# Attention stage rescheduled slot by slot, with other engines for the row sums, the division and the residual, and the expert numbers loaded five at a time

**Profile.** The page is one execution under the profiler, slowest core; times in us unless marked ns, Lnnn a source line. Parts: engine busy times, 40 slices in busy tenths (PEclk is TensorE's granted clock), DMA queues, the critical chain, the costliest instruction groups (busy, mean ns, idle before and its releaser), DMA issues.

```text
span 1166.9 us, 26687 instructions
## 1 busy us (share of the span) xinstructions
PE 801.7 (69%) x6926; PEld 634.7 (54%) x6927; DVE 821.5 (70%) x2811; ACT 564.8 (48%) x1004; POOL 532.2 (46%) x504
## 2 busy tenths in 40 slices
PE   3276776466999999924656665667573198888886
PEld 2265665363666666613555664556462066666664
DVE  6898888844888888834678777778655076666674
ACT  3356554203666666606766665665641044444442
POOL 0017666761777776741002231331133545656655
PEclk9778777657999999966887777876965599999998
DMA  9723342145443343325211330420011953333331
GB/s 290 241 83 124 135 147 83 51 143 133 96 90 82 89 91 85 69 91 199 108 73 49 135 111 37 146 74 5 34 39 39 307 122 92 88 92 85 92 85 35
DMA packets 157961, 121.69 MB, mean 104 GB/s; under 512 B 105344, under 2 KB 121614, under 8 KB 157896
## 3 DMA queue, kind: packets, MB, share of 16 engines
q1 hardware_dynamic: 139528, 83.26, 25.7%
q0 software_dynamic: 17216, 35.46, 9.0%
q10 hardware_dynamic: 1152, 2.23, 0.5%
HBM read 61.23 MB, written 47.04 MB: 93 GB/s over the span
## 4 chain that ended last, share of the span: by engine, by line
PE 42%; issue 15%; DVE 12%; ACT 7%; POOL 6%; DMA 3%; SPq 1%; ACTq 1%; DVEq 0%; POOLq 0%
PE ps L919 6%; PE ps L938 5%; PE ps L921 5%; PE ps L920 5%; PE ps L939 5%; PE ps L940 5%; POOL slots L536 4%; PE ps L1000 3%; PE ps L930 3%; PE ps L989 2%; DVE stage L1413 2%; PE ps L825 2%; ACT stage L736 1%; ACT eb L692 1%; DVE stage L1389 1%
## 5 line engine op out<-in xcount | busy, mean ns | idle before, releaser
L692 ACT ACTIVATE eb<-ps,cw 128x256 f32<-128x256 f32 (+1 forms) x392 | 205.8, 557 | 210.6 <-PE ps L921 192.5
L1342 DVE TENSOR_TENSOR adjF<-eb,adjI 128x512 f16<-128x512 f32 x274 | 191.7, 700 | 36.9 <-ACT adjI L696 28.8
L938 PE MATMUL ps<-wx,adjI 128*128 x1096 | 199.3, 220 | 0.7 <-DVE adjF L1342 0.6
L940 PE MATMUL ps<-wx,adjF 128*128 x1096 | 198.3, 219 | 0.0
L939 PE MATMUL ps<-wx,adjI 128*128 x1096 | 198.2, 219 | 0.0
L1341 DVE CAST adjI<-eb 128x512 f16<-128x512 f32 x235 | 109.1, 464 | 106.1 <-ACT eb L692 103.0
L919 PE MATMUL ps<-rows,wx 128*128 128x256 f16 (+1 forms) x392 | 126.5, 323 | 67.1 <-DMA rows<-slots 33.7
L989 PE MATMUL ps<-cw,stage 128*128 128x128 f32 x256 | 56.6, 360 | 120.4 <-DVE stage L1413 120.0
L938 PEld LDWEIGHTS ps<-wx,adjI 128*128 128x128 f16 x1096 | 107.2, 98 | 36.4 <-issue 22.1
L920 PE MATMUL ps<-rows,wx 128*128 128x256 f16 (+1 forms) x392 | 125.9, 321 | 0.0
L921 PE MATMUL ps<-rows,wx 128*128 128x256 f16 (+1 forms) x392 | 125.7, 321 | 0.0
(11 more groups left out here) (199 smaller groups left out, 1831.1 us busy)
## 6 DMA issues: line engine op xcount, KB each, us to landing
adjI<-in_adj_dram SPq DMA_DIRECT2D x32, 1024.0 KB, 5.4
eb<-ys SPq DMA_DIRECT2D x32, 256.0 KB, 5.0
adjI<-slots SPq DMA_DIRECT2D x59, 130.0 KB
slots<-padr POOLq DMA_DIRECT2D x16, 272.0 KB, 5.6
stage<-in_L_ffn_W_dram SPq DMA_DIRECT2D x3, 1024.0 KB, 9.1
slots<-padr SPq DMA_DIRECT2D x9, 288.0 KB, 2.5
slots<-padr ACTq DMA_DIRECT2D x8, 272.0 KB
rows<-slots SPq DMA_TRANSPOSE x98
```

The source lines that it names most:

```text
L692: last = nc.scalar.activation(place(l, hbuf(q), c), place(l, bank(q), c), ACT.Gelu, bias=bias, scale=1.0 / WS)
L938: nc.tensor.matmul(o, hhi[k][:, at:at + P], weight(l, e, own, 1, 0), start=False, stop=False)
L940: last = nc.tensor.matmul(o, hlo[k][:, at:at + P], weight(l, e, own, 1, 0), start=False, stop=(c == 3 and h == g // P - 1))
L1342: nc.vector.tensor_tensor(lo, hbuf(q), hi, ALU.subtract).then_inc(S["lo"], 1)
```

**Timings so far.**

- time, median of 3: 1170.28 us
- the profiled execution: its own time, its span: 1168.62 us, 1166.9 us
- busy over the span: PE, DVE, ACT, POOL: 801.7, 821.5, 564.8, 532.2 us
- attention, window 750 to 850 us, busy: PE, DVE, ACT, POOL: 67.15, 75.16, 60.37, 23.52 us
- experts 0, window 350 to 380 us, busy: PE: 29.35 of 30 us
- experts 1, window 980 to 1140 us, busy: PE, DVE, ACT, POOL: 134.23, 109.02, 69.05, 96.47 us of 160
- granted TensorE clock: 750 to 850 us, 980 to 1140 us: 0.76, 1.00

**Reference program.**

```python
x = x + gnn0(layernorm(x), adj)           # x: (16, 512, 128) f32, adj: (16, 512, 512)
x = x + ffn0(layernorm(x))                # top 2 of 8 experts, hidden 512, weighted by their probabilities
x = x + gat(layernorm(x), adj)            # attention over the graph, the stage that changes
x = x + ffn1(layernorm(x))                # top 2 of 8 experts, hidden 256, unweighted

def gat(h, adj, W, a):                    # per batch of 512 nodes
    Wh = h @ W.T; s1 = Wh @ a[:128]; s2 = Wh @ a[128:]
    e = leaky_relu(s1[:, :, None] + s2[:, None, :], 0.2)
    p = softmax(where(adj == 0, NEG_BIG, e), axis=-1)
    return elu(p @ Wh)
```

**Change tried.** Row sums come from the accumulator output of the maximum on VectorE in place of a column of ones in the product; the maximum becomes a `scalar_tensor_tensor`. The division moves from VectorE to ScalarE; VectorE keeps the reciprocal. The residual of experts 0 is added to x in SBUF by accumulating transfers that GpSimd issues, in place of transfers to a buffer and adds on VectorE. The parts of `body_c` are put into other slots on all engines, and the PSUM banks of the transposes are shared in another way. In the expert stages TensorE loads five groups' expert numbers at once from a table with another layout, the second bias is put between the matmuls of the next group, and experts 1 gets its first rounded half from a second activation on ScalarE as experts 0 did.

```diff
 # GpSimd
+            def combine(i, k):
+                for j in range(2):
+                    if k == 1:
+                        pool.wait_ge(C[f"k{j}"], 16 * (i + 1))
+                    b = 2 * i + j
+                    nc.gpsimd.dma_start(xbatch(b), ys[bass.ds(b * N + k * TOK, N), :].rearrange("(p t) d -> p (t d)", t=T),
+                                        accum_op=ALU.add).then_inc(C[f"{'ky'[k]}{j}"], 16)
             def body_c(i, o):
-                if has(i + 1):
-                    norm_power(i + 1)
+                if has(i + 2):
+                    combine(i + 2, 0)
+                    combine(i + 2, 1)
                 if has(i - 1):
                     route_power(i - 1)
                 if has(i - 2):
-                    scatter(1, i - 2, o)
+                    scatter(1, i - 2, o, 0, 6)
+                if has(i + 2):
+                    norm_power(i + 2)
+                if has(i - 2):
+                    scatter(1, i - 2, o, 6, TP)
...
+            for i in range(2):
+                for k in range(K):
+                    combine(i, k)
             norm_power(0)
+            norm_power(1)
 # ScalarE
+            def divide(b, j, t):
+                if t == 0:
+                    wait(act, C["add"], b - 1)
+                wait_alone(act, (C["rec"], 4 * b + t + 1), (C["av"], 4 * b + t + 1))
+                rec = rowb[j][:, 5 * T + t:5 * T + t + 1]
+                nc.scalar.activation(hpb[j][:, t * D:(t + 1) * D], av(t), ACT.Copy, scale=rec).then_inc(C["fin"], 1)
...
+                    if q < 2 and has(p):
+                        divide(2 * p + 1, 1, T - 2 + q)
+                    if q >= 2 and has(i):
+                        divide(2 * i + (q - 2) // T, (q - 2) // T, (q - 2) % T)
...
-                        if l == 0 and m == 0:
+                        if m == 0:
                             wait_alone(act, (S["y"], n - 1))
-                            nc.scalar.activation(hhi[k4 % 2][:, 0:N], bank(q), ACT.Gelu, bias=bias, scale=1.0 / WS).then_inc(S["hi"], 1)
+                            nc.scalar.activation(hhi[k4 % 2][:, 0:GS[l]], bank(q)[:, 0:GS[l]], ACT.Gelu, bias=first, scale=1.0 / WS
+                                                 ).then_inc(S["hi"], 1)
 # TensorE, experts
-                def body(n, k4):
-                    now = of(n, k4, not isinstance(n, int) and k4 == 1)
-                    then = of(n + 1, (k4 + 1) % 4, True)
+                def body(n, k4, d):
+                    now, then = of(d), of(d + 1)
+                    bias = second_bias(n, k4, now)
                     for m in range(BANKS[l]):
-                        up(n + 1, (k4 + 1) % 4, m, then)
+                        up(n + 1, (k4 + 1) % 4, m, then, bias if m == 0 else None)
                         down(n, k4, m, now)
...
+                with pe.Fori(1, 1 + turns) as i:
+                    look_up(4 * i + 1, 5)
+                    for d in range(4):
+                        body(4 * i + 1 + d, (1 + d) % 4, d)
 # TensorE, attention
-                                            whE[j][:, c * (D + 1):(c + 1) * (D + 1)], start=(c == 0), stop=(c == T - 1))
+                                            whE[j][:, c * (D + 1):c * (D + 1) + D], start=(c == 0), stop=(c == T - 1))
 # VectorE
-                nc.vector.tensor_tensor(part(2, t), part(0, t), part(1, t), ALU.max).then_inc(C["p"], 1)
-            def divide(b, j, t):
-                dve.wait_ge(C["av"], 4 * b + t + 1)
-                rec = rowb[j][:, 5 * T + t:5 * T + t + 1]
-                ch(nc.vector.reciprocal(rec, av(t)[:, D:D + 1]))
-                nc.vector.tensor_scalar(hpb[j][:, t * D:(t + 1) * D], av(t)[:, 0:D], rec, None, ALU.mult
-                                        ).then_inc(C["fin"], 1)
+                nc.vector.scalar_tensor_tensor(part(2, t), part(0, t), 1.0, part(1, t), ALU.mult, ALU.max,
+                                               accum_out=rowb[j][:, 3 * T + t:3 * T + t + 1]).then_inc(C["p"], 1)
+            def invert(b, j, t):
+                wait_alone(dve, (C["p"], 4 * b + t + 1))
+                nc.vector.reciprocal(rowb[j][:, 5 * T + t:5 * T + t + 1], rowb[j][:, 3 * T + t:3 * T + t + 1]).then_inc(C["rec"], 1)
...
             def body_c(i, o):
                 p = i - 1
                 for q in range(2 * T):
                     if has(i):
-                        take_max(2 * i + q // T, q % T)
-                    if q < 2 and has(p):
-                        divide(2 * p + 1, 1, T - 2 + q)
-                    if q >= 2 and has(i):
-                        divide(2 * i + (q - 2) // T, (q - 2) // T, (q - 2) % T)
-                    if q == 0 and has(i + 1):
-                        c_statistics(i + 1)
...
-                    if q in (4, 5) and has(i + 2):
-                        c_combine(i + 2, q - 4, 0)
-                        c_combine(i + 2, q - 4, 1)
...
+                        take_max(2 * i + q // T, q // T, q % T)
+                    if q == 0 and has(p):
+                        invert(2 * p + 1, 1, T - 1)
+                    if q > 0 and has(i):
+                        invert(2 * i + (q - 1) // T, (q - 1) // T, (q - 1) % T)
+                    if q in (0, 1) and has(i):
+                        c_sums(2 * i + 1, 1, q)
+                    if q == 0 and has(p):
                         c_add(p, 1 - o, 0)
+                        route_sums(p, 1 - o, 0)
+                    if q == 1 and has(p - 1):
+                        route_top(1, p - 1)
...
+                    if q == 2 and has(p - 1):
+                        route_ids(1, p - 1)
...
+                    if q == 4 and has(p - 1):
+                        route_places(1, p - 1, o)
...
+                    if q == 6 and has(i + 2):
+                        c_statistics(i + 2)
...
+                    if q == 7 and has(i + 2):
+                        graph_shift(i + 2)
```

More of the change, by code:

```diff
@@ L308, in chosen @@
             own = regs[0:(1 + l)]
-            eng.load(own, tab[l][0:1, bass.ds(n * 4 + 1, 1 + l)])
+            eng.load(own, tab[l][0:1, bass.ds(n * 2 + QN, 1 + l)])
             return [eng.snap(r, min_val=0, max_val=E - 1 - l) + s for s, r in enumerate(own)]
@@ L478, in load_y @@
             def load_y(b, j):
-                wait(sp, C["comb"], K * (b - 1))
+                wait(sp, C["y1"], K * (b - 1))
                 for k in range(K):
@@ L567, in _ @@
                 put_back(0, n, n % 4)
+            for k in range(4):
+                pool.wait_ge(M[0][f"sc{k}"], 16 * (GS[0] // P) * len(range(k, NQS[0], 4)))
+            for i in range(2):
+                for k in range(K):
+                    combine(i, k)
             norm_power(0)
+            norm_power(1)
             stream(pool, body_c)
@@ L716, in wh_part, with copy_pt @@
                 nc.scalar.activation(v3(whE[j][:, :], D + 1)[:, :, 0:D], halves(2, D), ACT.Copy).then_inc(C["wh"], 1)
[L718 to L722, removed]
+            def copy_pt(b, t, q):
+                act.wait_ge(C["ptr"], 4 * b + t + 1)
+                wait(act, C["av"], 4 * b + t - 1)
+                nc.scalar.activation(part(3, t), turned(q), ACT.Copy).then_inc(C["pt"], 1)
+            def divide(b, j, t):
[4 more added lines that the diff above has]
+                nc.scalar.activation(hpb[j][:, t * D:(t + 1) * D], av(t), ACT.Copy, scale=rec).then_inc(C["fin"], 1)
             def elu_exp(b, j):
@@ L744, in body_c @@
                     if q == 0 and has(p):
-                        copy_pt(2 * p + 1, T - 1)
+                        copy_pt(2 * p + 1, T - 1, 7)
                     if q > 0 and has(i):
-                        copy_pt(2 * i + (q - 1) // T, (q - 1) % T)
+                        copy_pt(2 * i + (q - 1) // T, (q - 1) % T, q - 1)
+                    if q < 2 and has(p):
+                        divide(2 * p + 1, 1, T - 2 + q)
+                    if q >= 2 and has(i):
+                        divide(2 * i + (q - 2) // T, (q - 2) // T, (q - 2) % T)
                     if q == 0 and has(i + 1):
-                        mask(C, 2 * i + 2, 0, i + 1)
+                        norm(C, i + 1, 0)
                     if q == 1 and has(i):
                         wh_part(2 * i + 1, 1)
+                    if q == 1 and has(i + 1):
+                        norm(C, i + 1, 1)
+                    if q == 2 and has(i + 1):
+                        graph_x(C, i + 1, 0)
                     if q == 2 and has(p):
                         elu_exp(2 * p + 1, 1)
-                    if q == 2 and has(i + 1):
-                        norm(C, i + 1, 0)
                     if q == 3 and has(i + 1):
-                        norm(C, i + 1, 1)
-                        graph_x(C, i + 1, 0)
+                        mask(C, 2 * i + 2, 0, i + 1)
                     if q == 4 and has(i + 1):
@@ L763, in body_c @@
                         wh_part(2 * i + 2, 0)
-                    if q == 5 and has(p):
+                    if q == 6 and has(p):
                         route_x(1, p, 0)
```

(113 more changed lines are left out.)

103 lines of the change are left out of this document (42 added, 61 removed).

**Estimate beforehand.** The prediction took the in-order chain between engines, VectorE fullest, to set attention's slots, and TensorE to be full in experts 0. From 1170 us it took 44 for attention and 14 for experts 1: 1112 us, range 1080 to 1145.

**Effect.** New time over old: 1.0094, so slower.

The changed kernel takes 1181.13 us (median of 4 runs, 1177.95 to 1186.69) against 1168.93 us before (median of 4, 1165.01 to 1172.32): ratio 1.0094, 95% interval 1.0056 to 1.0133. It is slower by about 1%, where 1112 us had been forecast. The profiled execution took 1177.95 us, its span is 1176.3 us.

A forecast was written before the change was run, and what follows sets the result against it.

The forecast's parts named there:

- experts 1 as a gain of 14 us: Experts 1: larger register loads recover about 0.25 us of TensorE's 0.57 us idle a group, over some 58 groups 14 us.
- Experts 0 as unchanged: Experts 0: TensorE is full (29.35 of 30 us), so fewer register loads bring nothing.
- Attention as 44 us: Attention: 5.5 us less in each of 8 pairs, from VectorE's relief and the new slot order, 44 us.
- VectorE's relief from adds and scalings: Attention: adds and scalings leave VectorE, accumulator reads come; 4.9 us a pair less, reaching the period whole.
- the new order of the slots: Attention: about 0.6 us a pair more, since with two engines so full little of the waiting can go.
- The start of attention as unchanged: Start of attention: gives nothing; adding transfers run one behind the other, but the mask's load of adj is as late.
- The named rival: Attention: GpSimd waits between adding transfers, delaying VectorE; 3 us a pair more, 1194 us; slower by over 1% had chance 0.03.

**Why the prediction was wrong.**

**The main cause.** The change makes the kernel 12 us slower (1181.1 us against 1168.9) because the second expert stage (experts 1) goes from 223 to 290 us, which outweighs the 75 us that attention gains. With only the expert stages' instructions as before the change, the kernel took 1107.0 us, and experts 1 took 224 us. Two parts of the change make up most of the 66 us. The second bias, put among the matmuls of the next group's up product, waits there for VectorE's result of two groups back; that closes a loop over TensorE, ScalarE and VectorE of 4.2 to 4.4 us a group, where a group took 3.56 us with the expert stages' old instructions, and 3.1 to 3.3 away from the loop's turns with the bias alone put back. Putting the bias alone back gave 34 us in experts 1 and a kernel of 1146.8 us. The load of ten registers at each turn of the loop takes 2.5 us and starts only when TensorE's last matmul has been issued, so nothing hides it: TensorE stands for 3.0 us there, and the group behind the turn, partly at the lower clock, took up to 6.0 us where others took 4.2 to 4.4. Loading group by group again gave 27 us and 1154.3 us. Both together gave 55 of the 66 us and 1124.0 us. The rounding activation, the extra step of ScalarE, is worth 2 us in experts 1 when it alone is taken out (the groups away from the turns got some 0.3 us shorter, but the granted clock was 0.85 where it was 0.88), and 10 us once the other two are back, where it is all that still differs in this stage.

**The failed step: experts 1 as a gain of 14 us.** The prediction read TensorE's 23.2 us of idle time with no producer in experts 1 as the cost of many register loads and took fewer, larger loads to be less: 0.25 us in each of 58 groups. The trace of before had the durations: 0.30 us for one register and 0.54 us for two, and after the change about 1.3 us for five and 2.50 us for ten. The time goes by the register, so 13 loads of 2.5 us and one of 1.0 (34 us) are about as long as 73 loads of 0.54 us (39 us). Only their place changed, from pieces that queued matmuls partly covered (idle pieces of at most 1.6 us) to 3 us in one piece. And it put the rest of the change in experts 1 at nothing, without a reason: the bias's new place and the wait that goes with it were in the diff (34 us), and so was the rounding activation (2 to 10 us).

**Experts 0 as unchanged: missed by 5 us.** It takes 229.6 us where it took 224.4, and 224.3 with its old instructions back. The step that failed is that fewer register loads cost nothing where TensorE is full. At each of the 8 turns of this loop TensorE stood for 0.7 to 1.2 us before an up matmul, behind a load of five numbers that took 1.3 to 1.5 us; before the change it stood for 0.2 to 0.4 us. The profile puts most of it down to ScalarE's gelu, but at the second turn that gelu ended at 331.4 us, the load ran from 330.2 to 331.7, and the matmul started at 332.35. TensorE's waits from 280 to 490 us, changed and then before (us in total, times, longest):

```profile
PE ps L954 <- ACT eb L710: 7.8, 8, 1.2
```

```profile
PE ps L919 <- ACT eb L692: 2.3, 7, 0.4
PE ps L919 <- issue: 0.2, 1, 0.2
```

The 5.3 us between the two are the whole loss of the stage. That points to the loads and away from the bias, before which TensorE did not wait here; the loads were not put back by themselves in this stage.

**Attention as 44 us: the direction held, the size did not.** It gains 75 us (327.0 to 251.8), 9.4 us in each of the 8 pairs where the prediction had 5.5: 4.9 us as VectorE's relief from adds and scalings, and 0.6 for the new order of the slots. The term mis-sized was the second: even if the relief reached the period whole, 4.5 us a pair are left where the prediction had 0.6, and more if it did not. Of the relief, 2.8 us a pair come from moving the division to ScalarE, and with the division put back on VectorE (and the experts' code of before) attention took 254.7 us against 253.9. In the new order, then, that trade between the two engines is worth nothing measurable; in the old order it was not tried. VectorE was idle for a quarter of the old stage (151.7 us busy of 200) while waiting in order for the others; in the new order ScalarE is busy for 170 of 200 us. That the new order brought most of the gain is an argument from what remains, and not shown: the adding transfers in place of VectorE's adds, the row sums and the PSUM banks changed with it and were not taken apart. The granted clock rose too, from 0.75 to 0.86 between 600 and 800 us, and the median transpose of the stage went from 406 to 273 ns; how much of the gain is this, and how much of it only follows from fuller engines, was not separated.

**The start of attention as unchanged: missed by 12 us.** The prediction let the adding transfers, which run one behind the other, cost nothing because the masks are as late. The chain of waits of the changed kernel (start us, us, what) shows two transfers in a row of 10.3 and 11.1 us, and the power for the norm (L522) behind the second in GpSimd's program, though it needs only the first pair's:

```profile
522.74 10.32 DMA xs<-ys
...
534.41 11.06 DMA xs<-ys
...
546.68 1.74 POOL rc L522
```

VectorE had the first pair's statistics ready at 544.0 us and the power started at 546.4, so its place cost some 2.4 us; the rest lies in the transfers themselves, which landed the first pair's rows at 541.4 us. The start was equally late (57 to 60 us in place of 47.5) in every kernel that has the adding transfers, whatever its expert stages; it was not undone by itself.

**The named rival** (GpSimd's waits between two adding transfers make every pair 3 us longer, 1194 us) came near the time by accident: GpSimd did wait there, at most 3.4 us at a time, and attention got shorter all the same. The way in which the time ended slower was not the one named.

The Trainium skill, in "DMA: Bandwidth & Descriptors", section "Latency and other measured facts", gives `tensor_load` a floor of about 600 ns and says that the compiler unrolls four times to amortize it. By that rule one load of ten would beat five of two. The traces here disagree: one register took 0.30 us from the table in SBUF, and ten took 2.50 against 2.70 for five loads of two, so that bundling saves next to nothing. In "Runtime: NRT & Kernel Launch", section "Instruction fetch mechanics", it puts a load at about 200 ns a register even in bulk; the traces agree in kind, with 0.25 us for each register from the table in SBUF.

**What to carry to other kernels.**

A wait that moves up in an engine's program holds everything behind it: before moving an instruction into another product, follow its wait once round all engines and compare the length of that loop with the time of a group. Ask of a cost that is to be bundled whether it has a fixed part at all; where it goes by the item, bundling only turns many covered pieces into one that nothing covers. And when parts of a change act in different stages, time them apart: here 63 us of gain were hidden behind 66 and 5 of loss.

**What the runs showed of the hardware.**

A load of registers on TensorE's queue from a table in SBUF took 0.30 us for one register, 0.54 for two, about 1.3 for five and 2.50 for ten.

The granted TensorE clock was lower where the idle time came in long pieces. From 930 to 1070 us, within experts 1, it was 0.88 in the changed kernel and 0.88 with the second bias alone put back, both with about 3 us of idle time at each turn of the loop. It was 0.98 with the register loads alone put back, where the longest piece was 1.6 us and experts 1 still took 263 us, and 1.00 with the expert stages' instructions as before the change. The rows of the changed kernel and of the one with the loads put back (busy PE, PEld, DVE, ACT, POOL; granted clock, DMA share, GB/s):

```profile
930.00:1070.00 140.00, 105.42 (x1038) 79.18 (x1036) 66.52 (x135) 55.86 (x138) 56.43 (x56) 0.88 0.28 68
```

```profile
930.00:1070.00 140.00, 110.51 (x1173) 83.08 (x1173) 76.09 (x155) 62.79 (x155) 63.05 (x62) 0.98 0.32 76
```

At the lower of its two levels (1.2 GHz; the other is 2.4) the same matmul takes longer. In the changed kernel, behind the idle piece of 3.00 us at 1000.92 us, the up matmuls first ran at 0.28 us and then, from 1002.89 us on, at 0.42, until 1006.42 had them at 0.27 again:

```profile
1000.92 0.28 PE L954 MATMUL ps<-rows,wx 128*128 128x256 f16 x1 [3.00 <-issue]
...
1002.89 0.42 PE L954 MATMUL ps<-rows,wx 128*128 128x256 f16 x1
...
1006.42 0.27 PE L954 MATMUL ps<-rows,wx 128*128 128x256 f16 x1
```

So part of the 27 us that the loads put back alone gave is probably the clock's; the two were not separated. The Trainium skill, in "TensorE: Matmul & The Clock Gate", section "Part 1: The HAM clock gate", says that the clock takes one of two levels by how busy the engine has lately been; the trace agrees.

An adding transfer of 256 KB from HBM into SBUF landed in 3.7 us at the least and 4.4 us in the median, against 5.0 for the plain load before, and in 11.1 us at the most, at the start of attention.
